# A two-layer perceiver: marks, column sums, shifts and context scaling moved between engines

### What is the reference?

```python
def _moe(x, wg, w1, b1, w2, b2):           # layer 0: eight experts, each takes up to 128 of 1024 tokens
    ...
    disp = jnp.zeros((E * cap, D), x.dtype).at[slot].set(xf, mode='drop').reshape(E, cap, D)
    h = jnp.einsum('ecd,edf->ecf', disp, w1) + b1[:, None, :]
    y = (jnp.einsum('ecf,efd->ecd', h, w2) + b2[:, None, :]).reshape(E * cap, D)
    out = jnp.where(keep[:, None], gate_val[:, None] * y[jnp.minimum(slot, E * cap - 1)], 0.0)
...
y2 = _ln(y1 + _moe(y1, wg, w1, b1, w2, b2), ln2_g, ln2_b)
...
def _L1_xattn_ref(q, k, v, norm_w, norm_b, norm1_w, norm1_b, Wq, bq, Wk, bk, Wv, bv, Wo, bo):
    # layer 1: x (16 x 64 x 256) reads the context (16 x 1601 x 256) with 16 heads of 16
    qn, kn, vn = (layernorm(t, norm_w, norm_b) for t in (q, k, v))
    Q, K, V = qn @ Wq + bq, kn @ Wk + bk, vn @ Wv + bv      # cut into heads
    A = jax.nn.softmax(scale * jnp.einsum('blhe,bshe->bhls', Q, K), axis=-1)
    O = jnp.einsum('bhls,bshd->blhd', A, V) + Q
    out = O put back to (b, l, 256)
    return layernorm(out, norm1_w, norm1_b) @ Wo + bo + out
```

### Which lines change?

In `phase_experts` GpSimd begins to scale the context once the last expert's low part is there, not while it is computed. The column sums go behind the back products, and the sixteen shift products follow them, into a bank of their own; ScalarE scales the sums to means, and GpSimd adds them to the weights in place of VectorE. In `phase_heads_read` the shift products are gone from the head of TensorE's stream, and the marks are written by ScalarE in four copies that lie between its other early work, in place of one GpSimd copy.

```diff
--- before.py
+++ after.py
@@ -44,6 +44,7 @@
 NLEAF, NNODE, DEPTH, TREES = 16, 15, 4, 3
 HALF = N // 2
 LEAVES = 32 * (TREES - 1) + NLEAF
+SHIFT_BANK = 2
 
 
 PACKS = {
@@ -1224,6 +1225,7 @@
 
     nc, sig, ps = core.nc, core.sig, core.psum
     w1, w2, scaled = shared.w1, shared.w2, shared.scaled
+    means = shared.rowstd[:, 0:2 * D].rearrange("p (w d) -> p w d", w=2)
     with ExitStack() as ctx:
         scratch = scratch_of(core, ctx, "c_ln")
         y1T = core.tensor(ctx, "c_y1T", [P, KD, N])
@@ -1295,9 +1297,14 @@
             pool.memset(shared.raw[:, :, S:S + S % 2], 0.0).then_inc(sig("c_pad"), 1)
             pool.wait_ge(sig("c_pad"), 1)
             pool.wait_ge(sig("c_rowstd_in"), 16)
+            pool.wait_ge(sig("c_yL"), E)
             for q in range(4):
                 pool.wait_ge(sig(f"c_raw_in{q}"), 16)
                 scale_columns(pool, shared.raw, shared.rowstd, q).then_inc(sig("c_scaled"), 1)
+            for n in range(2):
+                pool.wait_ge(sig("c_means"), n + 1)
+                pool.tensor_tensor(scaled[:, n, :, :], scaled[:, n, :, :],
+                                   means[:, n, :].unsqueeze(1).broadcast_to([P, KD, D]), ALU.add).then_inc(sig("c_centred"), 1)
 
         @block.tensor
         def _(pe):
@@ -1365,12 +1372,6 @@
 
             experts(pe, hidden, output)
 
-            for n in range(2):
-                pe.wait_ge(sig("c_gained"), 2 * n + 2)
-                for k in range(KD):
-                    last = pe.matmul(ps[:, n, 0:D], core.p("moe_ones"), scaled[:, n, k, :],
-                                     start=(k == 0), stop=(k == KD - 1))
-                last.then_inc(sig("c_colsum_ps"), 1)
             pe.wait_ge(sig("c_yL"), E)
             pe.wait_ge(sig("c_placeT"), E)
             for t in range(NT):
@@ -1381,6 +1382,19 @@
                                          start=(e == 0 and h == 0), stop=(e == E - 1 and h == 1))
                 if t % 2:
                     last.then_inc(sig("c_back_ps"), 1)
+            for n in range(2):
+                pe.wait_ge(sig("c_gained"), 2 * n + 2)
+                for k in range(KD):
+                    last = pe.matmul(ps[:, n, 0:D], core.p("moe_ones"), scaled[:, n, k, :],
+                                     start=(k == 0), stop=(k == KD - 1))
+                last.then_inc(sig("c_colsum_ps"), 1)
+            for w, col in (("l1_wk", 0), ("l1_wv", 2)):
+                for m in range(KD):
+                    for k in range(KD):
+                        last = pe.matmul(ps[:, SHIFT_BANK, col + m:col + m + 1], core.w(w)[:, k, m * P:(m + 1) * P],
+                                         core.p("n_bcol")[:, k:k + 1], start=(k == 0), stop=(k == KD - 1))
+            last.then_inc(sig("c_shift_ps"), 1)
+            pe.wait_ge(sig("c_shift_ps"), 1)
 
         @block.scalar
         def _(act):
@@ -1401,6 +1415,11 @@
                     act.activation(scaled[:, n, k, :], core.w(w)[:, k, :], ACT.Copy, scale=core.p("n_wcol")[:, k:k + 1])\
                        .then_inc(sig("c_gained"), 1)
             for i in range(NT // 2):
+                if i == NT // 2 - 1:
+                    act.wait_ge(sig("c_scaled"), 4)
+                    for n in range(2):
+                        act.wait_ge(sig("c_colsum_ps"), n + 1)
+                        act.activation(means[:, n, :], ps[:, n, 0:D], ACT.Copy, scale=-1.0 / D).then_inc(sig("c_means"), 1)
                 act.wait_ge(sig("c_ln_var"), i + 1)
                 act.activation(scratch[3][:, 2 * i:2 * i + 2], scratch[2][:, 2 * i:2 * i + 2], ACT.Sqrt)\
                    .then_inc(sig("c_ln_std"), 1)
@@ -1496,10 +1515,6 @@
                 dve.tensor_tensor(low, y[:, u % 2, :], high.bitcast(F32), ALU.subtract).then_inc(sig("c_yL"), 1)
 
             experts(dve, hidden, output)
-            for n in range(2):
-                dve.wait_ge(sig("c_colsum_ps"), n + 1)
-                dve.scalar_tensor_tensor(scaled[:, n, :, :], ps[:, n, 0:D].unsqueeze(1).broadcast_to([P, KD, D]),
-                                         -1.0 / D, scaled[:, n, :, :], ALU.mult, ALU.add).then_inc(sig("c_centred"), 1)
             _, moments, var, std, rstd = scratch
 
             def finish(i):
@@ -1734,6 +1749,7 @@
             store_own(0, 0)
             load_stack(0, 0)
             store_own(0, 1)
+            sp.wait_ge(sig("d_marks"), 4)
             sp.dma_start(stack[MARKS, 1, :, :].bitcast(F32), stack[MARKS, 0, :, :].bitcast(F32))\
               .then_inc(sig("d_marks_in"), 16)
             load_stack(0, 1)
@@ -1810,12 +1826,6 @@
 
             for q in (2, 3):
                 low_rows(pool, 0, q, f"d_rowlows0{q}")
-            for q in (2, 3):
-                pool.wait_ge(sig(f"d_rowlows0{q}"), 1)
-            pool.tensor_copy(stack[MARKS, 0, :, :],
-                             core.p("ident")[MARKS, MARKS].unsqueeze(2).broadcast_to([4, 4, SE]))\
-                .then_inc(sig("d_marks"), 1)
-            pool.wait_ge(sig("d_marks"), 1)
             own_queries(0, 0)
             own_lows(0, 0)
             own_queries(0, 1)
@@ -1884,13 +1894,6 @@
 
         @block.tensor
         def _(pe):
-            for w, col in (("l1_wk", 0), ("l1_wv", 2)):
-                for m in range(KD):
-                    for k in range(KD):
-                        last = pe.matmul(ps[:, V_BANK, col + m:col + m + 1], core.w(w)[:, k, m * P:(m + 1) * P],
-                                         core.p("n_bcol")[:, k:k + 1], start=(k == 0), stop=(k == KD - 1))
-            last.then_inc(sig("d_shift_ps"), 1)
-
             def fill(b, u, n, tops=(), nxt=None):
 
                 tops = list(tops)
@@ -2072,8 +2075,8 @@
                                          natT[:, k, cols], start=(k == 0), stop=(k == KD - 1))
                     last.then_inc(sig(f"{tag}_ps"), 1)
 
+            pe.wait_ge(sig("d_shifts"), 1)
             pe.wait_ge(sig("d_weights"), 2)
-            pe.wait_ge(sig("d_shifts"), 1)
             for n in range(3):
                 fill(0, 0, n)
             turn(TILES[0], 0, "d_n0", 1)
@@ -2098,7 +2101,7 @@
                 for v in FIRST_TOPS.get(n, ()):
                     find_top(0, 0, v)
             shift(0, 0)
-            pe.wait_ge(sig("d_marks"), 1)
+            pe.wait_ge(sig("d_marks"), 4)
             pe.wait_ge(sig("d_marks_in"), 16)
             batches(pe, batch)
             weigh(B - 1, 1, 1, NC - 1)
@@ -2233,6 +2236,11 @@
                 act.activation(QT[:, 0, cols], ps[:, first, 0:len(tiles) * P], ACT.Identity,
                                bias=core.p("l1_bq")[:, 0:1]).then_inc(sig(f"{tag}_a"), 1)
 
+            def mark(j):
+
+                act.activation(stack[MARKS, 0, j, :], core.p("ident")[MARKS, 96 + j:97 + j].broadcast_to([4, SE]), ACT.Copy)\
+                   .then_inc(sig("d_marks"), 1)
+
             def split(n, dst):
 
                 act.activation(dst[:, 0, :, :], scaled[:, n, :, :], ACT.Copy).then_inc(sig("d_weights_high"), 1)
@@ -2256,15 +2264,19 @@
             take_fill(0, 0, 3)
             project(TILES[0], 2, "d_Q0", 1)
             own_highs(0, 0)
+            mark(0)
             take_fill(0, 0, 4)
             turn(TILES[1], 0, "d_natT", 1)
             own_highs(0, 1)
+            mark(1)
             take_fill(0, 0, 5)
             own_highs(1, 0)
             turn(TILES[2], 2, "d_natT", 2)
             project(TILES[1], 0, "d_QT", 1)
+            mark(2)
             for n in range(6, 8):
                 take_fill(0, 0, n)
+            mark(3)
             project(TILES[2], 2, "d_QT", 2)
             for n in range(8, FILLS):
                 take_fill(0, 0, n)
@@ -2454,9 +2466,8 @@
             measure(range(3))
             split(0, wk)
             low_rows(dve, 0, 0, "d_rowlows00")
-            dve.wait_ge(sig("d_shift_ps"), 1)
             for n, (dst, bias) in enumerate(((bk, "l1_bk"), (bv, "l1_bv"))):
-                last = dve.tensor_tensor(dst[:, :], ps[:, V_BANK, 2 * n:2 * n + 2], core.p(bias), ALU.add)
+                last = dve.tensor_tensor(dst[:, :], ps[:, SHIFT_BANK, 2 * n:2 * n + 2], core.p(bias), ALU.add)
             last.then_inc(sig("d_shifts"), 1)
             measure(range(3, NT))
             low_rows(dve, 0, 1, "d_rowlows01")
```

### What did one profiled run look like?

The page is one execution under the profiler, slowest core; times in us unless marked ns, Lnnn a source line. Parts: engine busy times, 40 slices in busy tenths (PEclk is TensorE's granted clock), DMA queues, the critical chain, the costliest instruction groups (busy, mean ns, idle before and its releaser), DMA issues. The chain is left out here.

```text
span 1496.9 us, 29134 instructions
## 1 busy us (share of the span) xinstructions
PE 1356.0 (91%) x11182; PEld 1097.9 (73%) x11182; DVE 1011.8 (68%) x2025; ACT 641.5 (43%) x1217; POOL 697.0 (47%) x588
## 2 busy tenths in 40 slices
PE   6899767689788999999999999999999996789998
PEld 3556454479767888888888888888888865457787
DVE  6998743545666877777787777777776656364454
ACT  3556213300043655555555554555555432423322
POOL 0242011210255877977688668776886433412200
PEclk9999979789989999999999999999999966799999
DMA  9998134007156877797779776977684540220000
GB/s 359 411 383 319 46 150 175 1 1 246 67 136 178 208 196 184 203 225 197 181 201 233 192 175 187 231 193 176 176 207 105 124 111 8 88 113 0 1 1 29
DMA packets 107575, 240.11 MB, mean 160 GB/s; under 512 B 30218, under 2 KB 76634, under 8 KB 104746
## 3 DMA queue, kind: packets, MB, share of 16 engines
q1 hardware_dynamic: 89070, 216.75, 51.3%
q10 hardware_dynamic: 18368, 21.50, 4.2%
HBM read 152.96 MB, written 6.40 MB: 106 GB/s over the span
## 5 line engine op out<-in xcount | busy, mean ns | idle before, releaser
L2325 DVE TENSOR_REDUCE d_top<-psum 128x1 f32<-128x400 f32 (+2 forms) x512 | 285.9, 574 | 83.4 <-PE psum L1936 75.1
L1840 POOL TENSOR_TENSOR d_ring<-d_ring 128x512 f32<-128x512 f32 x224 | 287.6, 1284 | 72.0 <-ACT d_ring L2150 54.3
L2150 ACT ACTIVATE d_ring<-psum 128x512 f32<-128x512 f32 (+1 forms) x416 | 229.8, 595 | 174.3 <-PE psum L1954 126.3
L1954 PEld LDWEIGHTS psum<-d_queries,d_stack 100*128 100x128 f32 (+1 forms) x1664 | 211.1, 193 | 44.0 <-issue 24.9
L1954 PE MATMUL psum<-d_queries,d_stack 100*128 100x128 f32 (+1 forms) x1664 | 230.6, 280 | 11.2 <-DVE d_queries L2340 5.9
L1936 PE MATMUL psum<-d_stack,d_queries 96*128 96x400 f32 (+1 forms) x512 | 203.4, 400 | 5.9 <-DVE d_top L2325 4.8
L1920 PE MATMUL psum<-d_wv,d_rowsT 128*128 128x256 f32 (+1 forms) x1248 | 206.8, 283 | 0.0
L1920 PEld LDWEIGHTS psum<-d_wv,d_rowsT 128*128 128x128 f32 (+1 forms) x1248 | 192.7, 186 | 1.9 <-issue 0.5
L1771 POOL TENSOR_TENSOR d_rowsT<-shared,d_rowsT 128x768 fp32r<-128x768 f32 (+2 forms) x62 | 118.3, 1910 | 149.9 <-ACT d_rowsT L2121 149.9
L1910 PE MATMUL psum<-d_rowsT,d_wk 128*128 128x384 f32 (+2 forms) x768 | 159.7, 358 | 4.5 <-DVE d_stage L2316 4.1
L1970 PE MATMUL psum<-d_ring,shared 128*32 128x128 f32 (+1 forms) x3328 | 147.8, 287 | 0.0
(11 more groups left out here) (414 smaller groups left out, 2180.2 us busy)
## 6 DMA issues: line engine op xcount, KB each, us to landing
d_stack<-d_stage SPq DMA_DIRECT2D x384, 200.2 KB, 4.3
a_cT<-ctxT_dram SPq DMA_DIRECT2D x14, 1601.0 KB, 13.7
a_cR<-ctx_rows_dram ACTq DMA_DIRECT2D x12, 1664.0 KB, 10.8
shared<-moe_w_dram SPq DMA_DIRECT2D x16, 1024.0 KB, 9.9
shared<-row_stds_dram SPq DMA_DIRECT2D x16, 801.0 KB, 6.7
shared<-ctxT_dram SPq DMA_DIRECT2D x32, 384.0 KB, 6.9
shared<-ctx_rows_dram SPq DMA_DIRECT2D x12, 896.0 KB, 6.0
shared<-ctx_rows_dram SPq DMA_DIRECT2D x12, 768.0 KB, 5.6
```

The source lines that it names most:

```text
L1840: pool.tensor_tensor(sums[:, 0, m, :], first, ring[:, slot_of(u, m, c), :], ALU.add)\
L1954: last = pe.matmul(ps[0:w, S_BANK + (m + c) % 2, j * P:(j + 1) * P], stack[0:STACKED, m, j, c * P:c * P + w], queries[0:STACKED, m, j, :], ...
L2150: act.activation(ring[0:w, slot_of(u, m, c), :], ps[0:w, S_BANK + (m + c) % 2, :], ACT.Exp)\
L2325: dve.tensor_reduce(top[:, m, v:v + 1], ps[:, M_BANK + v % 2, 0:min(w, S - s0)], X, ALU.max)\
```

### What were the times without the change?

| what | value |
| --- | --- |
| time, median of 3 | 1497.56 us (1497.34 to 1498.24) |
| the profiled execution | 1498.66 us, span 1496.9 us |
| TensorE matmul, VectorE, ScalarE, GpSimd busy | 91%, 68%, 43%, 47% of the span |
| last VectorE work of `phase_experts`, first work of the next phase | 409.85 us, 411.19 us |
| TensorE waits ahead of the second read's first turn (L2060) | 5.20 us |
| one ScalarE activation of 128x512 in the batches (L2150) | 0.595 us |

### What happened to the run time?

New time over old: 0.9962, so close to no change.

The changed kernel takes 1490.95 us (median; 1487.85 to 1496.42) against 1497.45 us before (1493.6 to 1498.41): a ratio of 0.9962, 95% interval 0.9948 to 0.9977, or 5.7 us (3.4 to 7.8). A later comparison of the same two kernels gave 0.9957 (0.9938 to 0.9976). The profiled execution took 1487.85 us, 10.8 us under that of before, which is more than the medians differ by; single executions of one kernel spread by 8 us and more (in a later comparison the kernel before took 1491.28 to 1504.52 us), so the traces are compared stretch by stretch.

A forecast was written before the change was run, and what follows sets the result against it. From its seventh slice the kernel was taken as mostly TensorE-bound, the two seams as bound by VectorE chains that GpSimd holds up. 4.7 + 1.2 = 5.9 us gave 1491.7 us, between 1489.5 and 1494.8.

The forecast's parts named there:

- The forecast of 4.7 us for the marks: Second read: without GpSimd's 5.52 us copy beside VectorE's 128x8 product, about 4.7 us come off the path to TensorE's turn.
- ScalarE's four pieces of the marks cost nothing: Second read: four ScalarE pieces, estimated 1.5 us each, fall where ScalarE waits for TensorE; nothing counted.
- the shift products bring nothing at the head of the stage: Second read's head: the sixteen shift products (3.55 us) leave, but VectorE still waits for other work; nothing counted.
- the 1.2 us kept at the experts' end: End of the experts: of about 2.0 us gained, some is handed back and about 1.2 us kept.
- 2.0 us gained by GpSimd's wait for the last expert: Last expert: VectorE's cast and subtract take at most 0.43 us each, so back products start about 2.0 us earlier.
- 0.8 us handed back by the work moved behind the experts: Experts' end: column sums, their scaling and adding, and shift products follow the back products beside VectorE's tail, costing 0.8 us.
- the forecast sum of 5.9 us: Whole kernel: 4.7 us from the second read plus 1.2 us from the experts' end.
- the lead is carried to the end: After both seams: the TensorE-bound batches carry the 5.9 us to the kernel's end.

### Why was the prediction right, and where a term was off?

**The main cause.** The time fell because GpSimd's 5.52 us copy of the marks no longer holds up a VectorE product of 128x8 on the path to TensorE: 4.86 us with the copy beside it, 0.17 us without, and TensorE's first turn (the first transpose of the queries) in the second read starts 10.4 us after that stage's start instead of 15.1 us. With the marks alone moved to ScalarE the kernel before took 1492.99 us against 1497.23, a ratio of 0.9968 (0.995 to 0.9986). With them put back in the changed kernel nothing was left, 1.0001 (0.9985 to 1.0018). With the marks on ScalarE and a GpSimd copy of the same size added that nobody reads, nothing was left either, 0.9995 (0.998 to 1.0011).

**The forecast of 4.7 us for the marks was right**: 15.09 less 10.38 is 4.71 us. The product ended at 424.70 us, 0.03 us after the copy (419.15 + 5.52); it waited for the end of a neighbour's instruction. Not every VectorE instruction is held: the reciprocal of 128x8 ahead of it, at 419.62 us and with the copy already running, took 0.19 us. It reads one tensor, the product reads two from SBUF. The Trainium skill (SBUF — State Buffer, "Who interferes with whom") says that a VectorE instruction with two SBUF inputs contends with a GpSimd instruction that reads SBUF. The Trainium skill (the same page, "SBUF: two separate sides") says that whichever of the two starts first holds the ports for its whole length, and the other blocks. The trace agrees, with 4.86 against 0.17 us. The Trainium skill (SBUF — State Buffer, "Who interferes with whom") also says: "Issue order, not op shape, decides who blocks." The trace agrees there too: the product is tiny, came second, and lost all the time that the copy still had to run. Reading one tensor does not keep an instruction free, though: casts and tensor_scalars with one tensor were held as well (before, the last cast of the experts took 1.12 us beside GpSimd, 0.29 us without; the 128x8 variance below ends with a GpSimd instruction).

**The forecast that ScalarE's four pieces of the marks cost nothing was right.** They took 1.54 us each (estimated 1.5; the 0.595 us of a 512-wide activation, scaled by width alone, would give 1.86), and from GpSimd's first work on the queries behind the turn to the first product for the scores' maxima it is 15.87 us, before 15.86.

**The forecast that the shift products bring nothing at the head of the stage was right.** In the changed kernel with the marks put back on GpSimd, the products are gone from the head and the turn is still 15.08 us after the stage's start. VectorE still waits for other work, as forecast: its variance (a tensor_scalar of 128x8, 0.87 us) ends with two GpSimd subtracts, in the changed kernel at 417.84 us (the subtracts at 413.73 + 4.07 = 417.80). Against the stage's start that is 7.84 us (417.84 less 410.00), and before it was 7.85 us (418.17 + 0.87 less 411.19), so the wait behind the one that was removed had the same end.

**The term that was off is the 1.2 us kept at the experts' end: 0.83 us was kept** (the second read starts 27.13 instead of 27.96 us after VectorE's subtract for the last expert but one). The forecast was 2.0 us gained by GpSimd's wait for the last expert, less 0.8 us handed back by the work moved behind the experts. The gain was sized well: without that wait the stage starts 2.09 us later. What is handed back is 1.26 us, by the changed kernel with that wait taken out against the kernel before (29.22 less 27.96). The trace shows where: VectorE's last tile starts 19.59 us after that subtract (402.46 less 382.87), before 21.77 us (405.00 less 383.23), so up to there 2.18 us are won; then GpSimd's late adds of the column means to the weights hold VectorE's last variance (0.59 instead of 0.17 us) and its last two products (1.78 instead of 0.87 us), 1.33 us together. The adds stand beside two-input products once more, which is the fault that the change removes elsewhere. No run took the adds alone away, so that they are the whole of the 1.26 us is read from the trace and not shown by a run.

**The sum.** 4.71 + 0.83 is 5.5 us; the first turn comes 43.05 us (42.93 in a second trace) after the same subtract before and 37.51 (37.52) after. The ratios give 5.7 us (3.4 to 7.8) and, of 1499.54, 6.4 us (3.6 to 9.3). What lies between 5.5 and those is not settled and is within their intervals; that the forecast sum of 5.9 us lies as near to 5.7 as it does is in part luck. That the lead is carried to the end, as forecast, is shown by these repeated times and not by single traces: from the 801st to the 1201st score product of the second read it is 188.7 and 189.1 us in the two traces after the change and 193.6 and 188.6 us in the two before.

### What carries over to other kernels?

A tiny VectorE instruction with a time of several microseconds is one to look at: lay GpSimd's timeline beside it, and see whether it ends with a GpSimd instruction. Then move the GpSimd work to ScalarE's idle time, in pieces that fit between its other work, or behind the last VectorE instruction on the path that it holds. Whoever moves GpSimd work should look at what VectorE does at the new place: here the work moved behind the experts gave back 1.26 of 2.09 us, and by the trace that is GpSimd's adds beside VectorE's last tile.

### What did the runs show of the hardware?

The hold by GpSimd is not only at the two seams. In the first trace after the change VectorE's 128x512 add of the batches (L2366), which reads two tensors from SBUF, took 1.07 us on average the 57 times that a GpSimd instruction was already running when it began, and 0.68 us the 71 times that none ran beside it; in the first trace before the change it was 1.05 and 0.68 us.

TensorE's granted clock fell to 0.5 (1.2 of 2.4 GHz) at various places between 423 and 471 us, in both kernels. Before, TensorE waited 5.20 us for the turn in the first trace and 4.88 us in the second, and it ran at the lower level from about 425.5 to 432.5 us and from 423 to 433 us. After, it waited 0.5 us there and in one trace stayed at the full level until 449 us, in the other fell at about 424.5 us all the same, until 428 us; GpSimd's first work on the queries came 5.23 and 5.94 us after the turn. A later stretch at the lower level moved the first score product between 31.3 and 33.7 us after that work, with the same instructions. This 2.4 us is nearly half of the change's gain, and on one pair of traces it would pass for a loss by the change. Before the fall at 449 us TensorE waited for VectorE's maxima, 1.1 us at most; the trace with the marks alone moved has the same waits without that fall. Whether the change makes it likelier is not shown: the full 2.4 us was there in four of five traces with the end of the experts changed, and in none of three without, of which one had 1.5 us. The times show no loss: all of the change gained 5.7 and 6.4 us, and the marks alone 4.8 us.
